# Interleaving GpSimd's gathers, sends and fetches in the expert stage

## The diff under test

In each expert's turn GpSimd used to issue four gathers (for expert e + 2), then one `extra_rows` and one `extra_fetch`, then four sends, then four fetches. Now it goes tile by tile: one gather, one send, one fetch, four times; the extra pair comes last. The wait for the transposes stands before the first gather only. The number of transfers and their sizes are the same.

```diff
                 for e in range(E):
-                    if e + 2 < E:
-                        pool.wait_ge(xt_ready, KD * (e + 2))
-                        for s in range(FIRST):
-                            rows_of(e + 2, s)
                     if e == 0:
                         pool.wait_ge(planned, PLAN_OWN)
...
-                    if e >= 1 and e < E - 1:
-                        extra_rows(e - 1)
-                        extra_fetch(e - 1)
                     if e == E - 1:
                         for r in range(PLACES - 1):
                             weights(r)
                     for s in range(FIRST):
+                        if e + 2 < E:
+                            if s == 0:
+                                pool.wait_ge(xt_ready, KD * (e + 2))
+                            rows_of(e + 2, s)
                         send(e * FIRST + s)
+                        if e + 1 < E:
+                            fetch((e + 1) * FIRST + s)
                     if e == E - 1:
                         weights(PLACES - 1)
-                    if e + 1 < E:
-                        for s in range(FIRST):
-                            fetch((e + 1) * FIRST + s)
+                    if e >= 1 and e < E - 1:
+                        extra_rows(e - 1)
+                        extra_fetch(e - 1)
```

## What the kernel has to compute

```python
x = x + ga * attention(layernorm(x) * (1 + ca) + sa)
h = layernorm(x) * (1 + cb) + sb                  # 4096 tokens x 256
# ffn(h), 8 experts, capacity C = 768 tokens each:
probs = softmax(h @ router_w.T)
chosen_e, chosen_p = argmax(probs), max(probs)
pos  = rank of the token within its expert;  kept = pos < C
buf  = tokens sorted into [expert, slot]           # E x C x 256
g    = gelu(buf @ w1[e] + b1[e])                   # 256 -> 1024
eo   = g @ w2[e] + b2[e]                           # 1024 -> 256
y    = eo[chosen_e, pos] * chosen_p * kept
out  = x + gb * y
```

## Baseline

| what | value |
|---|---|
| timed runs, median | 893.79 us |
| the profiled execution, span of its trace | 908.6 us |
| PE busy | 821.9 us (90%) |
| DVE busy | 661.3 us (73%) |
| POOL busy | 679.4 us (75%) |
| chain: PE `y_ps` (`down`, L1886) | 9% of the span |
| chain: PE `g_ps` (`up`, L1856) | 8% of the span |
| POOL gathers into `xb`, L951 | 32, mean 1111 ns |
| POOL sends to `out`, L1503 | 32, mean 1188 ns |
| one expert, 674.00 to 699.60 | 25.60 us, PE busy 22.37 |
| one expert, 699.60 to 725.30 | 25.70 us, PE busy 22.41 |
| one expert, 775.40 to 797.30 | 21.90 us, PE busy 21.90 |

### One profiled run, no edit

The page is one execution under the profiler, slowest core; times in us unless marked ns, Lnnn a source line. Parts: engine busy times, 40 slices in busy tenths (PEclk is TensorE's granted clock), DMA queues, the critical chain, the costliest instruction groups (busy, mean ns, idle before and its releaser), DMA issues. The chain is left out here.

```text
span 908.6 us, 21104 instructions
## 1 busy us (share of the span) xinstructions
PE 821.9 (90%) x8168; PEld 577.0 (64%) x8168; DVE 661.3 (73%) x1286; ACT 621.8 (68%) x1348; POOL 679.4 (75%) x486
## 2 busy tenths in 40 slices
PE   4886999999999999999999889765998889999896
PEld 1452467776776777676677679662665556658785
DVE  3845898898899889889988457975767656754342
ACT  3652688888888888888888747655665566546463
POOL 6106999999999999999999639647875566763631
PEclk9997799999999999999999989956999999999999
DMA  9401000000000000000000045756976777589940
GB/s 277 164 1 36 1 3 2 2 2 2 3 2 2 2 3 2 2 2 2 3 2 2 2 150 176 242 176 212 362 262 234 263 275 275 207 326 413 379 183 1
DMA packets 52277, 105.68 MB, mean 116 GB/s; under 512 B 11855, under 2 KB 42790, under 8 KB 49392
## 3 DMA queue, kind: packets, MB, share of 16 engines
q1 hardware_dynamic: 40386, 62.00, 19.9%
q0 software_dynamic: 9520, 42.10, 12.3%
q10 hardware_dynamic: 2272, 0.24, 0.2%
HBM read 70.39 MB, written 39.34 MB: 121 GB/s over the span
## 5 line engine op out<-in xcount | busy, mean ns | idle before, releaser
L854 POOL TENSOR_TENSOR prob_lo<-prob 128x1024 f16<-128x1024 f32 x218 | 406.2, 1903 | 13.9 <-ACT prob L813 13.9
L873 DVE TENSOR_REDUCE part_max<-x_ps 128x1 f32<-128x512 f32 x512 | 322.2, 681 | 38.1 <-PE x_ps L758 35.4
L813 ACT ACTIVATE prob<-st_ps 128x512 f32<-128x512 f32 x512 | 294.6, 596 | 57.7 <-PE st_ps L743 51.3
L758 PE MATMUL x_ps<-KX,CQ 98*128 98x512 f16 x512 | 202.2, 399 | 3.1 <-DVE part_max L873 1.7
L743 PE MATMUL st_ps<-CQ,KX 99*128 99x512 f16 x512 | 196.4, 385 | 3.3 <-ACT prob L813 1.6
L787 PE MATMUL acc_ps<-VV,prob 128*128 128x65 f16 x1776 | 136.4, 193 | 0.3 <-POOL prob_lo L854 0.3
L787 PE MATMUL acc_ps<-VV,prob_lo 128*128 128x65 f16 x1776 | 136.0, 193 | 0.0
L787 PEld LDWEIGHTS acc_ps<-VV,prob 128*128 128x128 bf16 x1776 | 123.0, 98 | 19.2 <-DVE both L897 5.3
L787 PEld LDWEIGHTS acc_ps<-VV,prob_lo 128*128 128x128 f16 x1776 | 115.3, 97 | 22.6
L758 PEld LDWEIGHTS x_ps<-KX,CQ 98*128 98x128 f16 x512 | 74.0, 145 | 42.3 <-DVE part_max L873 19.3
L1886 PE MATMUL y_ps<-split,act_h 128*128 128x256 f16 x512 | 87.2, 276 | 12.5 <-DVE yo L1762 4.7
(11 more groups left out here) (268 smaller groups left out, 1451.6 us busy)
## 6 DMA issues: line engine op xcount, KB each, us to landing
whole_weights<-in_L_ffn_w SPq DMA_DIRECT2D x16, 1024.0 KB
weight_rows<-split SPq DMA_DIRECT2D x8, 2048.0 KB
x<-in_L_attn_h_t SPq DMA_DIRECT2D x8, 512.0 KB, 8.8
out<-x SPq DMA_DIRECT2D x4, 1024.0 KB, 4.9
tbuf<-x SPq DMA_DIRECT2D x4, 1024.0 KB, 7.5
token_rows<-hs SPq DMA_DIRECT2D x4, 1024.0 KB, 5.1
tbuf<-spare SPq DMA_DIRECT2D x4, 1024.0 KB, 4.5
mod<-kept_gates SPq DMA_DIRECT2D x1, 2048.0 KB, 6.9
```

Of the source, the lines that this page charges most:

```text
L758: mm(x_ps[i % 3][:], queries_of[:, n % 2, b * P:(b + 1) * P, at_j], KX[0:QROWS, n % KRING, at_f * HALF:(at_f + 1) * HALF], start=True, sto ...
L813: nc.scalar.activation(prob[:, k, f * HALF:(f + 1) * HALF], st_ps[i % 2][:], ACT.Exp).then_inc(exp_done, 1)
L854: nc.gpsimd.tensor_tensor(prob_lo[:, k, :], prob[:, k, :], prob_top[:, k, :], ALU.subtract).then_inc(sub_pool, 1)
L873: nc.vector.tensor_reduce(part_max[:, n % 2, at_j, at_f:at_f + 1], x_ps[((n * ST + j) * 2 + f) % 3][:], AX.X, ALU.max).then_inc(smax_done, 1)
```

## On the chip

The kernel now needs 4.6% more time.

The changed kernel takes 934.57 us (932.43 to 937.3, 4 runs) against 893.6 us (891.93 to 894.35, 4 runs) for the kernel before: a ratio of 1.0463, 95% interval 1.0445 to 1.0481. It is 41 us slower; I had forecast about 4.5. The profiled execution of the changed kernel took 933.46 us, its span is 931.1 us.

The account below looks back on a forecast made before the run. The prediction took TensorE to bound the expert stage. Some 9 us lost waiting for the fourth gather, less 4 to 5 us regained from issue gaps, gave about +4.5 us: 898.3 us, range 888 to 906.

Parts of the forecast that it names:

- Where the path runs: Expert stage on GpSimd: earlier sends and fetches buy nothing; the fourth gather moves onto the path, behind the second tile's send.
- When the fourth gather is issued: GpSimd, from the start of an expert's up blocks: fourth gather starts near 9.2 us, ends its issue near 10.2.
- How long it takes to land: Fourth gather: TensorE can go on 1.64 us after its issue ends; lands near 11.8 to 12.2, wanted at 10.35 us.
- How many gathers are late: TensorE waits for the fourth gather, 1.5 to 2 us in about five experts: 8 to 10 us lost.
- What would come back: Issue gaps in TensorE's down tiles: about half of the loss is regained, 4 to 5 us.
- The other side: Bunched gathers cause down-tile issue gaps, about 3.5 us in each of three experts; they vanish, near 887 us; faster: chance 0.27.

## Review

### Why the prediction was wrong

The main cause of the outcome: in the new order, GpSimd issues gathers two to four of the tiles of the next expert but one behind the sends and fetches of the tiles just finished. The third and the fourth land after TensorE wants to transpose them. With the four gathers alone put back in front of the sends, the kernel took 893.95 us, so practically all of the 41 us is this. The forecast was 898.3 us, range 888 to 906; the time is 934.57.

*Where the path runs.* The prediction said that sends and residual fetches have slack, and that the fourth gather moves onto the path, behind the send of the second tile, which waits for VectorE's weight split. The path was right: putting only the gathers back leaves 1.2 us. The wait stood elsewhere: GpSimd waited for VectorE at the first tile's send (5.14 us), and the second tile's send followed 0.30 us after the issue before it, at 711.21, when VectorE had finished its tile at 709.49.

*When the fourth gather is issued.* Forecast: it starts 9.2 us after the start of the `up` blocks and ends its issue at 10.2. The trace: TensorE reaches the transposes at 721.41, so by the `up` time of 10.36 us it began its blocks near 711.0; the gather's issue runs from 718.32 to 720.18, that is 7.3 to 9.2 us. It was even earlier than forecast: the second tile's send went 0.2 us in, not 0.96, and the five issues between took 7.1 us, not 8.2, as the fetch that meets VectorE's split came before that send.

*How long it takes to land.* This step failed. I took 1.64 us from the end of the issue, from the first expert's gathers, which ran before the weights moved. Measured is 727.29 - 720.18 = 7.1 us. With 1.64 the gather would have landed at 721.8, 0.4 us late, so this term alone is nearly all of the wait. In this stage each expert moves a weight store of 2 MB and 2 MB of weight loads through the same DMA engines; with the store cut to 64 KB the median landing, from the start of an issue, fell from 8.9 to 4.9 us and the kernel to 910.5 us, while the old order, with the same cut, stayed at 892.97. So the store is one cause of the slow landing, and the larger in time: 24 of the 41 us. What the loads and GpSimd's own queue add was not tested. The Trainium skill, DMA: Bandwidth & Descriptors, section "Queues, rings and completion order", says that each DMA engine takes turns between its queues, a packet at a time; the runs agree so far as traffic of another queue lengthens the landing; they show no single packet.

*How many gathers are late.* I counted the fourth only, at 1.5 to 2 us in five experts. TensorE waits for the third as well: 2.67 and 2.50 us in one expert, 27.1 us in twelve waits over six experts. This follows from the same term: the third gather's issue ended at 714.94, and TensorE could go on at 724.46, 9.5 us later; with 1.64 it would have landed at 716.6, in time.

*What the wait does to the clock.* I left it out. After the two waits of that expert the granted clock is 0.50 for the 5.6 us from 727.3 to 732.9 (the lower level, 1.2 GHz), and 24 `down` matmuls take 5.00 us. It is not the same each time: in the 5.6 us behind the waits of the six experts the mean granted clock was 0.73, 0.54, 0.50, 0.70, 0.50 and 1.00. With the store cut, behind single waits of 2.5 to 3.0 us in five experts, it was 1.00 in three and 0.70 in two. One expert adds up: 29.8 us in the changed kernel against 21.9 with the gathers in front is 7.9 us; 5.2 are the waits, and half the clock over 5.6 us is about 2.8. From the first gather of the stage to the end of the last regular transposes the traces of these two kernels differ by 39.1 us (616.31 to 814.33 in the changed kernel, 616.46 to 775.38 with the gathers in front). Of these, 27.1 are the waits, and the six clocks above make about 11.4 more, an estimate: 5.6 us times what each lacks to 1.00. What follows is about a microsecond shorter in the changed kernel, so the extra tiles at the end add nothing to the loss.

*What would come back.* I took about 4.5 us off, for issue gaps of TensorE seen in the profile of the kernel before. That term had no more behind it than one execution: its trace was 15 us longer than the timed median, and with the gathers in front a `down` phase shows no such gaps (10.65 us for 96 matmuls). With only the store cut in the old order, 96 matmuls take 10.65 us as well. A trace that is longer than the timed runs has stretches that they lack.

*The other side.* The counter-case, that bunched gathers cause the gaps and spreading them ends near 887 us, falls: bunched again, the kernel has an expert of 21.88 us with TensorE busy throughout.

### What to carry to other kernels

An engine that issues DMAs in order turns every wait in its stream into a wait of all that stands behind it: issue first what has the nearest deadline and can go at once, and put issues that wait for results behind it. Take the landing time of a transfer from the stretch where it will run, with that stretch's traffic, and not from a quiet one. When a wait on TensorE of some microseconds is about to appear, look in the rows for what the granted clock did after other such waits, and price that too.

### What the runs showed of the hardware

- The same 128-row gather took 2.8 us from the start of its issue to landing (median) in the old order with the weight store cut to 64 KB, 4.9 in the new order with the same cut, and 8.9 in the new order with the full store of 2 MB. With the full store and the gathers back in front of the sends it took 6.3, unnoticed, since TensorE did not wait for it.
- A GpSimd issue of a fetch took 2.53 us beside VectorE's weight split, where most others take 1.0 to 1.1. The timeline of VectorE in the changed kernel, next to GpSimd's fetch at 707.07:

```profile
706.42 2.28 DVE L1751 TENSOR_TENSOR split<-whole_weights,split 128x2048 f16<-128x2048 f32 x1
```

  The Trainium skill, GPSIMD Engine Reference, section "Specifications", says that GpSimd shares its SBUF interfaces with VectorE and contends with VectorE instructions that have two SBUF inputs; the split is one, and the trace agrees, though no run here took it away.
- TensorE's granted clock fell to 0.50 after two waits of 2.67 and 2.50 us with one transpose between them; from 732.9 on, 5.6 us after the second wait, the matmuls were back at full speed. In the last expert with such waits, of 2.16 and 1.02 us, it was 1.00 behind them. With the store cut, after a single wait, its mean over the next 5.6 us was 0.70 twice (waits of 3.00 and 2.77 us) and 1.00 three times (2.80, 2.74 and 2.54 us).
